# First attention of a four-layer gated decoder: where each tile's value matmuls stand among the next tile's transposes

## What was changed

In the first attention (`not late`) TensorE's `values(t - 1)` moves from between the transposes of groups 0, 1 and the last scores of tile t+1 to behind the transpose of group 4. ScalarE's eviction `keep_outputs(t - 1)` moves in the same way to behind the exponentials of group 4. The attention of layer 2 keeps its order. No instruction is added or taken away.

```diff
@@ TensorE's loop
                     turn_scores(t, 1)
                 for key in extras(t, 0):
                     extra(key)
-                if prev:
+                if prev and late:
                     values(t - 1)
                 if nxt:
                     scores(t + 1, 1)
...
                     project(t - 2)
                 if now:
                     turn_scores(t, 4)
+                if prev and not late:
+                    values(t - 1)
                 if late and t == 3:
                     route_logits(1)
                 if not late:
@@ ScalarE's loop
                     exponentials(t, 1)
                 for key in extras(t, 0):
                     extra(key)
-                if prev:
+                if prev and late:
                     keep_outputs(t - 1)
                 if last_:
                     keep_turned(t - 2)
...
                 if now:
                     exponentials(t, 4)
+                if prev and not late:
+                    keep_outputs(t - 1)
                 if late and t == 4:
                     route.deviation(act, 2)
                 if not late:
```

## The computation

```python
def _L0_xattn_ref(x_q, x_kv, bias, Wq, Wk, Wv, Wo, ...):
    q = split(x_q @ Wq.T)
    k = split(x_kv @ Wk.T)
    v = split(x_kv @ Wv.T)
    scores = jnp.einsum('bhqd,bhkd->bhqk', q, k) / math.sqrt(DK) + bias   # bias [4, 16, 512, 154]
    p = jax.nn.softmax(scores, axis=-1)
    o = jnp.einsum('bhqk,bhkd->bhqd', p, v)
    o = o.transpose(0, 2, 1, 3).reshape(B, S, D)
    x = x_q + o @ Wo.T
    ...
x = x + jnp.tanh(g_xattn[0]) * _L0_xattn_ref(_layernorm(x, axis=-1), ctx_1024, fside_Bx16xSxS2_0, ...)
```

## Where the time went without the edit

| | us |
|---|---|
| Median of 3 runs | 1362.38 (1360.06 to 1365.81) |
| The profiled execution: its time | 1364.21 |
| The profiled execution: its span | 1362.4 |

### One profiled run, no edit

How to read it: one execution, slowest core, us unless ns; L and a number is a source line. 1 busy time by engine, 2 the same in 40 slices (tenths; PEclk the granted TensorE clock), 3 DMA queues, 4 the chain that set the end, 5 groups by cost and what they waited for, 6 DMA issues and landing times. The chain is left out here.

```text
span 1362.4 us, 26481 instructions
## 1 busy us (share of the span) xinstructions
PE 1087.1 (80%) x8602; PEld 755.0 (55%) x8602; DVE 701.9 (52%) x3339; ACT 601.8 (44%) x1510; POOL 480.5 (35%) x726
## 2 busy tenths in 40 slices
PE   4995875399989999989896765997577999962783
PEld 3774743287854666665343653787453444442673
DVE  4764557133367777635455633111766888764002
ACT  3552453233258766624221421432463666631453
POOL 2774435333314655514003536243011000056343
PEclk9997987599999999999997965799585999985887
DMA  7698131222029970001650003564232121105433
GB/s 201 184 262 229 39 109 34 68 81 90 15 77 141 165 128 2 2 1 53 127 118 8 2 17 112 148 178 123 53 93 72 58 71 57 38 16 159 121 109 98
DMA packets 148022, 124.60 MB, mean 91 GB/s; under 512 B 14025, under 2 KB 125017, under 8 KB 147896
## 3 DMA queue, kind: packets, MB, share of 16 engines
q1 hardware_dynamic: 133016, 104.13, 32.0%
q0 software_dynamic: 7824, 15.47, 4.0%
q10 hardware_dynamic: 7056, 3.42, 0.9%
HBM read 88.12 MB, written 37.70 MB: 92 GB/s over the span
## 5 line engine op out<-in xcount | busy, mean ns | idle before, releaser
L930 ACT ACTIVATE L_Z<-L_Z,L_nmx 128x154 f32<-128x154 f32 x256 | 105.2, 413 | 42.3 <-DVE L_nmx L980 42.2
L3397 DVE CUSTOM_DVE_ANT_0 L3s_masked<-L3s_psS,L3s_trilw 128x512 f32<-128x512 f32 (+3 forms) x256 | 109.8, 487 | 24.0 <-PE L3s_psS L3224 23.5
L319 POOL TENSOR_TENSOR L_Z<-L_Z,L_mx 128x512 f32<-128x512 f32 x84 | 89.4, 1064 | 89.1 <-DVE L_mx L666 89.1
L3352 ACT ACTIVATE L3s_E<-L3s_psT 128x512 f32<-128x512 f32 (+1 forms) x192 | 87.7, 530 | 49.1 <-PE L3s_psT L3237 48.9
L799 POOL TENSOR_TENSOR L_Z<-L_Z,L_rin 128x488 f32<-128x488 f32 x64 | 64.0, 1000 | 112.2 <-DVE L_rin L988 112.2
L666 DVE CUSTOM_DVE_ANT_0 L_Z<-L_psS,L_Z 128x154 f32<-128x154 f32 x256 | 63.4, 313 | 50.8 <-PE L_psS L369 34.7
L841 PE MATMUL L_psS<-L1k_G,L_xnT 128*128 128x462 f32 x192 | 82.4, 525 | 3.0 <-DVE L_nmx L980 1.6
L980 DVE CUSTOM_DVE_ANT_0 L_Z<-L_psS,L_mask 128x154 f32<-128x154 f32 x256 | 67.8, 313 | 11.5 <-PE L_psS L841 10.3
L540 ACT ACTIVATE L_E<-L_psT 128x512 f32<-128x512 f32 x84 | 46.3, 596 | 58.9 <-PE L_psT L382 58.9
L998 DVE COPY L_PT<-L_psT 122x512 f32<-122x512 f32 x64 | 43.6, 682 | 40.1 <-PE L_psT L851 39.3
L2441 DVE TENSOR_TENSOR L0f_h<-L0f_h,L0f_psB 128x384 f32<-128x384 f32 (+1 forms) x64 | 31.2, 488 | 63.5 <-PE L0f_psB L2403 48.1
(11 more groups left out here) (614 smaller groups left out, 2838.0 us busy)
## 6 DMA issues: line engine op xcount, KB each, us to landing
L_Z<-in_fside_Bx16xSxS SPq DMA_DIRECT2D x16, 1232.0 KB, 7.3
L2f_w<-in_L_ffn_W SPq DMA_DIRECT2D x39, 256.0 KB
slotsL<-empty SPq DMA_DIRECT2D x1, 8320.5 KB, 67.7
L1m_cb<-comb_rows SPq DMA_DIRECT2D x8, 1024.0 KB, 9.9
L3f_w<-in_L_ffn_fc_w SPq DMA_DIRECT2D x32, 256.0 KB
L0f_w<-in_L_ffn_W SPq DMA_DIRECT2D x24, 256.0 KB
L3s_QS<-q_parts SPq DMA_DIRECT2D x144, 32.0 KB
L3s_KS<-k_parts SPq DMA_DIRECT2D x48, 96.0 KB
```

Of the source, the lines that this page charges most:

```text
L319: nc.gpsimd.tensor_tensor(Z[:, t % NZ, h, 0:KM_], Z[:, t % NZ, h, 0:KM_], top.broadcast_to([P, HG, KM_]), ALU.subtract).then_inc(z_ready, 1)
L930: last = nc.scalar.activation(Z[:, t % 2, h], Z[:, t % 2, h], ACT.Exp, scale=-1.0, bias=nmx[:, t % 2, h:h + 1], accum_out=sums[:, t % 2, h ...
L3352: nc.scalar.activation(E[:, g.par, h, EO[group[0]]:EO[group[0]] + wd], psT[:, k, 0:wd], ACT.Exp).then_inc(t_free, 1)
L3397: last = nc.vector.tensor_tensor_reduce(masked[:, k, at:at + wd], psS[:, k, at:at + wd], trilw[:, S - wd:S], 1.0, LOW, ALU.add, ALU.max, m ...
```

## Measured

New time over old: 1.0163, so slower.

| | kernel before | changed kernel |
|---|---|---|
| Median | 1361.8 us (10 runs, 1355.44 to 1365.81) | 1383.65 us (10 runs, 1376.94 to 1389.82) |
| Ratio | | 1.0163, 95% interval 1.0136 to 1.019 |
| The profiled execution: its time | 1364.21 us | 1374.27 us |
| The profiled execution: its span | 1362.4 us | 1372.5 us |
| The first attention ends (first row of the closing statistics) | 170.34 us | 191.68 us |

The kernel became 21.9 us slower. The profiled execution of the changed kernel is a quick one: its attention ends 21.3 us later, but the stages behind took 11 us less than in the profile of before. So the attention is read from the trace, and the whole from the timed runs.

The account below looks back on a forecast made before the run. The prediction took TensorE's stream and VectorE's maxima taking turns to bound the first attention. Terms of 6, 10.8 and 3.7 us made 20.5 us slower, giving 1383 us, range 1374 to 1389.

Parts of the forecast that it names:

- The tile's price: Steady tile of the first attention: value matmuls leave the gap, stand behind the last transposes and push the next scores, 1.8 us.
- that of a tile that also transposes x: First-attention tiles that also transpose x for the next batch: those transposes fill half of the gap, so 0.9 us.
- the three terms: First attention: perhaps 6 us up to the stall's end, 10.8 us for six tiles from there, 3.7 us in the last two.
- the stall on the bias: Stall at 98 to 114 us: clearing starts 7.2 us later, perhaps 6 us reach its end; tiles 7 and 8 are absorbed.
- the tail: Last two tiles: evictions no longer hidden, last value matmuls wait for division, turning and projection; 0.9 + 0.9 + 1.9 = 3.7 us.
- the serial end: Last tile: its value matmuls wait some 2.7 us until that tile's division, turning and projection are done; 1.9 us of the sum.
- Nothing behind the attention gives it back: Stages behind the first attention: the next starts when it ends, so the whole 20.5 us is passed on.

## Afterwards

### Why the prediction was right, and where its sum was off

**The main cause.** In the kernel before, the 64 value matmuls of a tile ran inside a wait. TensorE can't issue the last scores of the next tile until VectorE has taken the maxima of its first twelve heads, 3.0 us after it starts on them, and the value matmuls filled that time: TensorE stood only 0.20 us there. Behind the last transposes they stand in TensorE's own time. The wait ahead of the last scores became 1.60 us, and a steady tile went from 6.91 to 8.80 us. Three runs show that this is what lengthens the tile. With the value matmuls moved by a single place, just behind those last scores, and the eviction left alone, a tile took 8.58 us with the same 1.60 us of wait. With the value matmuls issued twice, in the old place and in the new one, a tile took 8.79 us: in the old place of a steady tile they cost nothing even when they are extra work. With only ScalarE's eviction moved, a tile took 6.91 to 7.15 us and the kernel 1.0006 of the time before (0.9989 to 1.0022).

The crossing of that wait isn't the whole of the 21.9 us. With the value matmuls one place back, the attention ended 15.0 us later in its trace and the kernel took 1.0072 of the time (1.0043 to 1.0101, some 10 us). The rest came with the place behind the transposes: a tail of 27.6 us instead of 22.1, tiles with a lowered clock, and 0.22 us in each steady tile.

**The tile's price was predicted at 1.8 us and measured at 1.89; that of a tile that also transposes x at 0.9 and measured at 0.95** (9.86 against 8.91 us). Half of the matmuls back in the gap gave 7.92 us, 1.01 over the kernel before. The sum of the three terms was 20.5 us, the attention came out 21.3 us later in the trace and the kernel 21.9 us slower by the median. The total is good, and in part by luck, as errors in the terms cancelled. Up to the end of the stall on the bias the prediction had 6 us and the trace shows 3.6 (tile 10's maxima at 117.69 instead of 114.07 us), from there to tile 15's scores 9.0 and 10.2 us, and in the tail 5.5 and 7.5.

**The stall on the bias gave back more than predicted.** The kernel before waits 16.0 us for the bias of tile 10, whose transfer needs 32.1 us beside the clearing of the experts' tables. The prediction had the stall's end move by 6 us and absorb what two tiles add. In the trace the delay was 20.9 us at tile 10's scores and 3.7 us at tile 11's, where the prediction's terms give 7.8: with slower tiles the transfer was issued 24.8 us ahead of its use instead of some 15, and it landed in 22.7 us instead of 32.1. So the stall at tile 10 went, and 1.4 us of a stall were left at tile 11. The wait also swallowed the 6 us by which four tiles ahead of it had been longer than 8.80. The bare price shows where that stall is taken away: with the clearing issued ahead of tile 14 instead of tile 8, the kernel with the value matmuls in the gap took 1354.6 us and the one with them behind the transposes 1382.84 us, 28.2 us apart, against 20.1 us with the early clearing on the same chip. So about 8 us of the price (3 to 14 by the spread of the runs) was paid by a wait that was there anyway.

**The tail cost more than predicted.** From tile 15's scores to the attention's end the kernel before took 20.0 us and the changed one 27.6. The prediction has 1.8 us for tile 13's value matmuls and 3.7 us for evictions and the serial end, 5.5 together; it was 7.5. The step that failed there is that every matmul was costed at full clock: three blocks of 32 value matmuls in that tail took 1.79, 1.94 and 1.43 us where such a block takes 1.06 to 1.08 at full clock, together 1.9 us more.

**The clock was left out.** In the kernel before, the granted clock was 1.00 in every steady tile of the attention, and lower only around the stall (0.68 from 95.61 to 122.69 us). In the changed kernel three tiles ahead of the stall took 10.10 to 10.18 us at a granted clock of 0.83; in the one from 95.54 us a block of 32 value matmuls took 1.94 instead of 1.08 us. Other steady tiles took 8.80 us at 1.00. A fourth long tile, 10.83 us, stood at clock 1.00 and held a pause of 1.64 us. No wait of TensorE in the three tiles was longer than 1.60 us. With the value matmuls issued twice, most steady tiles took 8.79 or 8.80 us at clock 1.00, in the same stretch too; one took 9.78 us, also at 1.00, and one with a pause of 6.49 us stood at 0.81. So with that wait filled the tiles without a pause kept their clock.

But the wait of 1.60 us alone doesn't lower it: the kernel with the value matmuls one place back has the same wait, and in its trace the steady tiles took 8.58 or 8.59 us at 1.00, but for one in which TensorE had paused for 4.20 us. What in the order behind the transposes lowers it, no run separates. The Trainium skill, page "TensorE: Matmul & The Clock Gate" (Part 1), has the same two levels, 1.2 and 2.4 GHz, and ties them to how busy TensorE has been. By that rule a thinner stream risks the lower one; the traces agree where the value matmuls are doubled, and not where they stand one place back, a stream as thin that kept the clock. A second execution of the changed kernel had two such tiles ahead of the stall and three behind it, where nothing absorbs them, and an attention that ended 4.3 us later, 195.95 against 191.68 us. So the clock can make part of the spread from run to run (1376.94 to 1389.82 us).

**"Nothing behind the attention gives it back" held as far as it can be told.** With a bare pause of 19.2 us behind the attention of the kernel before, the kernel took 17.2 us more by the medians (10 to 21 us by the interval of the ratio), which doesn't exclude that some of it is given back. In eleven profiles the part behind the attention took 1181 to 1200 us and didn't follow the attention's delay: 1192.1 us in the kernel before, 1180.8 and 1188.2 us in the changed one, 1199.8 us with the value matmuls twice.

**What stays open.** The ratios of some variants are lower than their traces ask. With half of the value matmuls in the gap the attention ended 12.0 and 8.6 us later than in the one trace of the kernel before, and the times were 1.0005 (0.9983 to 1.0027) and 1.0038 (1.0023 to 1.0054) of it. With them one place back the attention ended 15.0 us later, and the ratio says 9.9 us (5.9 to 13.9). A likely reason is that the attention of the kernel before usually ends later than the 170.34 us of its only trace; with the pause behind it, it ended at 172.53 us. No second trace of the kernel before was taken, so this is argued and not shown.

### What to carry to other kernels

A block of work that stands inside its engine's wait for another engine is free as far as that wait has room, and its position in the instruction order is what makes it so: before moving it, look which wait follows it and how much of that wait it fills (here 1.9 us of work ahead of a wait of 0.20 us). Doubling such a block in place is a cheap test: if the period doesn't move, the gap is real, and moving the block out cost its full length here. In the tiles that also transpose x the doubled block did cost 1.0 us (10.88 against 9.86 us), and there moving it out had cost only 0.95. A stall on a transfer elsewhere in the same stage pays part of such a loss, so the price of a change has to be carried through the stage, and it shows in full only when that stall is removed.

### What the runs showed of the hardware

TensorE's clock fell without any long pause. In the changed kernel TensorE worked with a wait of 1.60 us and some of 0.4 us in each tile and still went to half clock for part of some tiles, 1.3 to 1.4 us lost each time, in two executions at different tiles. With the gap filled it did not, and neither did it with the same 1.60 us of wait where the value matmuls stood right behind the last scores, apart from one tile of each kernel in which TensorE had paused (6.49 and 4.20 us). Which part of the order lowers it stays open.

TensorE also stopped with nothing to wait for while the tables were being cleared, in the middle of the value matmuls. First the changed kernel, then the one with the value matmuls twice, from their timelines:

```profile
113.53 0.61 PE L400 MATMUL L_psO<-L_Er,L_Vr 104*32 104x128 f32 x13
115.78 0.85 PE L400 MATMUL L_psO<-L_Er,L_Vr 104*32 104x128 f32 x19 [1.64 <-issue]
```

```profile
108.32 0.41 PE L400 MATMUL L_psO<-L_E,L_V 128*32 128x128 f32 x2
115.21 1.71 PE L400 MATMUL L_psO<-L_E,L_V 128*32 128x128 f32 x27 [6.49 <-issue]
```

The 13 and 19 matmuls, and the 2 and 27, belong to one block with one wait ahead of it, so no semaphore stands between them. Around the second pause, from 107 to 122 us, the queue that clears the tables took 90% of the 16 DMA engines. The Trainium skill, page "Runtime: NRT & Kernel Launch" (Instruction fetch mechanics), says that each engine's instructions are streamed in through a DMA queue of its own. A fetch that is stuck behind the clearing would look like this; no run here tested it. In the kernel before with the clearing ahead of tile 14 a pause of 2.61 us, this time in the middle of the last scores, ended at 143.72 us, inside the clearing again. The pause belongs to a place in TensorE's program: in both executions of the changed kernel it came behind the 13th of the second 32 value matmuls of the same tile (1.64 and 0.72 us), and in both of the kernel with half of them in the gap behind the 9th (2.30 and 2.02 us).

In the kernel before, a transfer of 1.2 MB landed in 7.3 us by the median and in up to 32.1 us beside the clearing.
